# Group sums over the partitions: on VectorE with block transposes, in place of two TensorE matmuls

## What was changed

From batch 2 on, the two matmuls with the matrix `share` are gone, with their uses of the stage banks and the two readings out of PSUM. VectorE turns the 32x32 blocks of the per-partition sums into the first quadrant, sums over 128 values for each group, scales by 1/COUNT (with EPS added for the variance), spreads the result along a row, and turns that block to all four quadrants. The variance is ready at step 0 instead of step 2, the mean at step 6 instead of step 7, and semaphores of their own release the centring and the scaling.

```diff
 AHEAD = [("mean", 0), ("var", 0), ("u", 0), ("u", 1)]
-MIDDLE = {0: [("u", 2)], 1: [("u", 3), ("var", 1)], 2: [("v", 0)], 3: [("v", 1)],
-          4: [("v", 2)], 5: [("u", 0)], 6: [("u", 1)], 7: [("mean", 2), ("v", 3)]}
+MIDDLE = {0: [("u", 2)], 1: [("u", 3)], 2: [("v", 0)], 3: [("v", 1)],
+          4: [("v", 2)], 5: [("u", 0)], 6: [("u", 1)], 7: [("v", 3)]}
...
-        part = sb("part", [P, 2, GROUPS])
+        part = sb("part", [P, 2, Q32])
+        part_t = sb("part_t", [Q32, 2, QUADS, Q32])
+        total = sb("total", [Q32, 2])
+        along = sb("along", [Q32, 2, Q32])
...
             def group_stat(b, which, part_of):
...
-                if not at_once(nb):
-                    mm = pe.matmul(dst, share[:], part[:, int(var), :], start=True, stop=True)
-                elif var:
+                if var:
...
+            def over_partitions(nb, v, dst, done):
+
+                dve.wait_ge(sumsq_done if v else sum_done, nb + 1 if v else summed(nb))
+                for q in range(QUADS):
+                    t = dve.transpose(part_t[:, v, q], part[q * Q32:(q + 1) * Q32, v])
+                t.then_inc(part_turned[v], 1)
+                dve.wait_ge(part_turned[v], nb - 1)
+                dve.tensor_reduce(total[:, v:v + 1], part_t[:, v].rearrange("g q p -> g (q p)"), AX.X, ALU.add).then_inc(total_done[v], 1)
+                dve.wait_ge(total_done[v], nb - 1)
+                dve.tensor_scalar(along[:, v], total[:, v:v + 1].to_broadcast([Q32, Q32]), 1.0 / COUNT, EPS if v else 0.0,
+                                  ALU.mult, ALU.add).then_inc(along_done[v], 1)
+                dve.wait_ge(along_done[v], nb - 1)
+                for q in range(QUADS):
+                    t = dve.transpose(dst[q * Q32:(q + 1) * Q32], along[:, v])
+                t.then_inc(done, 1)
...
             def centre(b, ahead, z, k, part_of):
-                dve.wait_ge(stage_read, stage_use(b, ("mean", ahead), part_of) + 1)
+                if at_once(b + ahead):
+                    dve.wait_ge(stage_read, stage_use(b, ("mean", ahead), part_of) + 1)
+                else:
+                    dve.wait_ge(mean_done, b + ahead - 1)
...
             def batch(b, z, part_of="middle"):
...
                     if s == 0 and not last:
                         sum_squares(b + 1)
+                        over_partitions(b + 1, 1, var_eps, var_done)
...
-                    if s == 2 and not last:
-                        read_var(b, 1, part_of)
...
                     if s == 6 and further:
                         sum_x(b + 2, z)
+                        over_partitions(b + 2, 0, mean, mean_done)
                     if s == 7 and further:
-                        read_mean(b, 2, part_of)
                         centre(b, 2, z, 0, part_of)
```

More of the change, by code:

```diff
@@ L20 @@
 AHEAD = [("mean", 0), ("var", 0), ("u", 0), ("u", 1)]
-MIDDLE = {0: [("u", 2)], 1: [("u", 3), ("var", 1)], 2: [("v", 0)], 3: [("v", 1)],
-          4: [("v", 2)], 5: [("u", 0)], 6: [("u", 1)], 7: [("mean", 2), ("v", 3)]}
+MIDDLE = {0: [("u", 2)], 1: [("u", 3)], 2: [("v", 0)], 3: [("v", 1)],
+          4: [("v", 2)], 5: [("u", 0)], 6: [("u", 1)], 7: [("v", 3)]}
 SLOTS = {"first": {0: [("mean", 1), ("u", 2), ("var", 1)], 1: [("u", 3)], 2: [("v", 0)], 3: [("v", 1)], 4: [("v", 2)],
-                   5: [("u", 0)], 6: [("u", 1)], 7: [("v", 3), ("mean", 2)]},
+                   5: [("u", 0)], 6: [("u", 1)], 7: [("v", 3)]},
          "middle": MIDDLE,
-         "late": {**MIDDLE, 7: [("v", 3)]},
+         "late": MIDDLE,
          "last": {0: [("u", 2)], 1: [("u", 3)], 2: [("v", 0)], 3: [("v", 1)], 4: [("v", 2)], 5: [], 6: [], 7: [("v", 3)]}}
@@ L132, in attention_block @@
         share_mean = sb("share_mean", [P, P])
-        mean = sb("mean", [P, GROUPS])
-        var_eps = sb("var_eps", [P, GROUPS])
+        mean = sb("mean", [P, Q32])
+        var_eps = sb("var_eps", [P, Q32])
         rstd = sb("rstd", [P, GROUPS])
@@ L166, in attention_block @@
         rstd_done = sem("rstd_done")
+        part_turned = [sem(f"part_turned{v}") for v in range(2)]
+        total_done = [sem(f"total_done{v}") for v in range(2)]
+        along_done = [sem(f"along_done{v}") for v in range(2)]
+        mean_done = sem("mean_done")
+        var_done = sem("var_done")
         z_scaled = [sem(f"z_scaled{k}") for k in range(KC)]
@@ L665, in sum_x @@
                 dve.wait_ge(x_in, nb * 16 - 16)
-                dve.tensor_reduce(part[:, 0, :], grouped_sum_view(whole(front[:, z])), AX.XY, ALU.add).then_inc(sum_done, 1)
+                dve.tensor_reduce(part[:, 0, 0:GROUPS], grouped_sum_view(whole(front[:, z])), AX.XY, ALU.add).then_inc(sum_done, 1)
             def sum_squares(nb):
                 dve.wait_ge(squared, nb * KC - KC)
-                dve.tensor_reduce(part[:, 1, :], grouped_sum_view(whole(squares[:])), AX.XY, ALU.add).then_inc(sumsq_done, 1)
+                dve.tensor_reduce(part[:, 1, 0:GROUPS], grouped_sum_view(whole(squares[:])), AX.XY, ALU.add).then_inc(sumsq_done, 1)
+            def over_partitions(nb, v, dst, done):
[12 more added lines that the diff above has]
+                t.then_inc(done, 1)
             def local_stats(nb, k):
@@ L696, in read_mean @@
                 dve.wait_ge(stat_mm, (b + ahead) * 2 + 1)
-                dve.tensor_copy(mean[:], bank_of(("mean", ahead), part_of)[:, 0:GROUPS]).then_inc(stage_read, 1)
+                dve.tensor_copy(mean[:, 0:GROUPS], bank_of(("mean", ahead), part_of)[:, 0:GROUPS]).then_inc(stage_read, 1)
             def centre(b, ahead, z, k, part_of):
-                dve.wait_ge(stage_read, stage_use(b, ("mean", ahead), part_of) + 1)
+                if at_once(b + ahead):
+                    dve.wait_ge(stage_read, stage_use(b, ("mean", ahead), part_of) + 1)
+                else:
+                    dve.wait_ge(mean_done, b + ahead - 1)
                 f = by_group(front[:, z, k, :])
-                dve.tensor_tensor(f, f, over_positions(mean[:]), ALU.subtract).then_inc(centred[k], 1)
+                dve.tensor_tensor(f, f, over_positions(mean[:, 0:GROUPS]), ALU.subtract).then_inc(centred[k], 1)
             def read_var(b, ahead, part_of):
                 dve.wait_ge(stat_mm, (b + ahead) * 2 + 2)
-                dve.tensor_scalar(var_eps[:], bank_of(("var", ahead), part_of)[:, 0:GROUPS], EPS, None, ALU.add).then_inc(stage_read, 1)
+                dve.tensor_scalar(var_eps[:, 0:GROUPS], bank_of(("var", ahead), part_of)[:, 0:GROUPS], EPS, None, ALU.add).then_inc(stage_read, 1)
             def scale_half(k, n):
@@ L835, in first_batch @@
                         sum_x(2, 0)
+                        over_partitions(2, 0, mean, mean_done)
                     if s in (3, 6, 7):
@@ L839, in first_batch @@
                 turned_low(0, 7)
-                read_mean(0, 2, "first")
                 centre(0, 2, 0, 0, "first")
@@ L865, in batch @@
                     stage_read_out(b, s, part_of)
+            dve.memset(part[:], 0.0)
             for k in range(KC):
@@ L923, in centre @@
             def centre(b, ahead, z, part_of, k=1):
-                pool.wait_ge(stage_read, stage_use(b, ("mean", ahead), part_of) + 1)
+                if at_once(b + ahead):
+                    pool.wait_ge(stage_read, stage_use(b, ("mean", ahead), part_of) + 1)
+                else:
+                    pool.wait_ge(mean_done, b + ahead - 1)
                 f = by_group(front[:, z, k, :])
-                pool.tensor_tensor(f, f, over_positions(mean[:]), ALU.subtract).then_inc(centred[k], 1)
+                pool.tensor_tensor(f, f, over_positions(mean[:, 0:GROUPS]), ALU.subtract).then_inc(centred[k], 1)
             def scale_z(b, ahead, z, part_of, blocks=range(KC)):
-                pool.wait_ge(stage_read, stage_use(b, ("var", ahead), part_of) + 1)
-                pool.tensor_tensor(rstd[:], var_eps[:], power[:], ALU.pow).then_inc(rstd_done, 1)
+                if at_once(b + ahead):
+                    pool.wait_ge(stage_read, stage_use(b, ("var", ahead), part_of) + 1)
+                else:
+                    pool.wait_ge(var_done, b + ahead - 1)
+                pool.tensor_tensor(rstd[:], var_eps[:, 0:GROUPS], power[:], ALU.pow).then_inc(rstd_done, 1)
                 pool.wait_ge(rstd_done, b + ahead + 1)
```

## What the kernel has to compute

```python
def _gn(v, G=16, eps=1e-5):
    g = v.reshape(B_, H_, W_, G, C_ // G)      # v is x: (32, 256, 32, 32)
    m = jnp.mean(g, axis=(1, 2, 4), keepdims=True)
    s = jnp.var(g, axis=(1, 2, 4), keepdims=True)
    return ((g - m) / jnp.sqrt(s + eps)).reshape(v.shape)

xf = _gn(x).reshape(b, c, n)                   # b 32, c 256, n 1024
q = Wq xf + bq;  k = Wk xf + bk;  v = Wv xf + bv
content_content = jnp.einsum('bci,bcj->bij', q, k)
content_position = jnp.einsum('cp,bcj->bpj', rel, q)
attention = jax.nn.softmax(content_content + content_position, axis=-1)
out = x + jnp.einsum('bcj,bij->bci', v, attention)
```

## Where the time went without the edit

| what | value |
|---|---|
| median of three runs | 1801.38 us |
| the profiled execution | 1803.78 us, span 1802.0 us |
| granted TensorE clock, mean | 0.997 |
| TensorE matmul busy | 1784.6 us (99%) |
| VectorE busy | 1484.7 us (82%), 1651 instructions |
| ScalarE busy | 1115.9 us (62%) |
| GpSimd busy | 564.9 us (31%) |
| chain that ended last | TensorE 97%, VectorE 1%, issue 1% |
| L352, statistics matmuls of 128x16 | 120, 17.3 us, 220 ns each |
| L388, matmuls of 128x256 | 512, 146.8 us, 287 ns each |
| L779 reciprocal of 128x1 | 256, 158 ns each |
| L697 copy of the mean, L706 reading of the variance | 32 each, 151 and 173 ns each |
| GpSimd waiting for L697, L706 | 62.3 us, 60.8 us |

### One profiled run, no edit

How to read it: one execution, slowest core, us unless ns; L and a number is a source line. 1 busy time by engine, 2 the same in 40 slices (tenths; PEclk the granted TensorE clock), 3 DMA queues, 4 the chain that set the end, 5 groups by cost and what they waited for, 6 DMA issues and landing times.

```text
span 1802.0 us, 25384 instructions
## 1 busy us (share of the span) xinstructions
PE 1784.6 (99%) x8668; PEld 1509.0 (84%) x8668; DVE 1484.7 (82%) x1651; ACT 1115.9 (62%) x1409; POOL 564.9 (31%) x292
## 2 busy tenths in 40 slices
PE   7999999999999999999999999999999999999999
PEld 6788888888888888888888888888888888888888
DVE  6888888888888888888888888888888888888866
ACT  3666666666666656666666666666666666666654
POOL 3233333232332333323333323233233333232310
PEclk8999999999999999999999999999999999999999
DMA  2565445555455554455454545544555445455445
GB/s 68 139 155 137 128 110 154 132 128 140 116 140 129 144 146 120 113 147 144 128 131 117 148 128 136 144 116 128 136 149 134 128 111 154 131 129 142 117 115 129
DMA packets 121078, 236.07 MB, mean 131 GB/s; under 512 B 14048, under 2 KB 14816, under 8 KB 121056
## 3 DMA queue, kind: packets, MB, share of 16 engines
q1 hardware_dynamic: 119968, 235.19, 51.2%
q10 hardware_dynamic: 1088, 0.59, 0.1%
HBM read 67.96 MB, written 33.55 MB: 56 GB/s over the span
## 4 chain that ended last, share of the span: by engine, by line
PE 97%; DVE 1%; issue 1%; POOL 0%; ACT 0%; DMA 0%; ACTq 0%; DVEq 0%; POOLq 0%
PE scores L407 38%; PE sums L429 13%; PE sums L431 12%; PE sums L430 12%; PE stage L388 3%; PE stage L390 3%; PE stage L389 3%; PE stage L373 3%; PE stage L375 3%; PE stage L374 3%; PE stage L352 0%; PE scores L465 0%; PE scores L467 0%; PE scores L466 0%; POOL rstd L930 0%
## 5 line engine op out<-in xcount | busy, mean ns | idle before, releaser
L774 DVE TENSOR_REDUCE neg_max<-scores 128x1 f32<-128x1024 f32 x256 | 312.9, 1222 | 152.1 <-PE scores L407 149.4
L759 DVE TENSOR_TENSOR pt_lo<-pt_raw,pt_hi 128x1024 fp32r<-128x1024 f32 x252 | 381.7, 1514 | 43.1 <-ACT pt_hi L558 40.0
L946 POOL TENSOR_TENSOR u_lo<-u_sum,u_hi 128x512 fp32r<-128x512 f32 x126 | 163.2, 1295 | 769.7 <-ACT u_hi L538 769.7
L429 PE MATMUL sums<-pt_hi,v_hi 128*128 128x512 f32 x1008 | 392.5, 389 | 1.0 <-DVE resid L785 0.8
L431 PE MATMUL sums<-pt_hi,v_lo 128*128 128x512 f32 x1008 | 392.2, 389 | 0.0
L430 PE MATMUL sums<-pt_lo,v_hi 128*128 128x512 f32 x1008 | 392.1, 389 | 0.0
L769 DVE STREAM_TRANSPOSE blocks<-probs 128x1024 f32<-128x1024 f32 x256 | 317.6, 1241 | 87.6 <-ACT probs L571 83.9
L571 ACT ACTIVATE probs<-probs,row_inv 128x1024 f32<-128x1024 f32 x256 | 295.5, 1154 | 128.5 <-DVE row_inv L779 128.5
L565 ACT ACTIVATE probs<-scores,neg_max 128x1024 f32<-128x1024 f32 x256 | 284.6, 1112 | 142.7 <-DVE neg_max L774 141.1
L407 PE MATMUL scores<-z_hi,u_hi 128*128 128x512 f32 x1024 | 321.1, 395 | 2.9 <-DVE z_lo L718 2.9
L407 PE MATMUL scores<-z_lo,u_hi 128*128 128x512 f32 x1024 | 317.4, 391 | 0.0
(11 more groups left out here) (77 smaller groups left out, 2272.2 us busy)
## 6 DMA issues: line engine op xcount, KB each, us to landing
pt_raw<-blocks SPq DMA_DIRECT2D x512, 256.0 KB, 4.7
resid<-in_x SPq DMA_DIRECT2D x64, 512.0 KB, 5.4
out<-resid SPq DMA_DIRECT2D x63, 512.0 KB, 5.3
front<-in_x SPq DMA_DIRECT2D x30, 1024.0 KB, 8.0
front<-in_x SPq DMA_DIRECT2D x4, 512.0 KB, 4.8
out<-resid SPq DMA_DIRECT2D x4, 128.0 KB, 2.0
wq_sb<-in_L_conv_Wq ACTq DMA_DIRECT2D x1, 256.0 KB, 3.0
wk_sb<-in_L_conv_Wk ACTq DMA_DIRECT2D x1, 256.0 KB, 3.9
```

What stands on the lines that cost most here:

```text
L429: pe.matmul(sums[:, c, :], v_hi[:, t, w], pt_hi[:, slot, j, :], start=(t == 0), stop=False)
L759: dve.tensor_tensor(lo, of_tiles(pt_raw[:, h], 2 * quarter), hi.bitcast(F32), ALU.subtract).then_inc(pt_lo_done, 1)
L774: dve.tensor_reduce(neg_max[:, s % 2:s % 2 + 1], scores[s % 2][:], AX.X, ALU.max, negate=True).then_inc(max_done, 1)
L946: pool.tensor_tensor(u_lo[:, m, at], u_sum[:, c % 2, :], u_hi[:, m, at].bitcast(F32), ALU.subtract).then_inc(u_ready, 1)
```

## Measured

The kernel now needs 8.5% more time.

The changed kernel took 1952.88 us (median of four runs, 1951.24 to 1959.54) against 1801.45 us: a ratio of 1.0848, with a 95% interval of 1.0821 to 1.0874. It is 151 us slower, where 32 us were forecast.

The account below looks back on a forecast made before the run. TensorE, busy 99% of the span, was taken as the bound. A 1.7 us stall less 0.44 saved made 1.25 us worse per batch, 36 us over 29 batches, taken as 32: 1833 us, range 1787 to 1862.

Parts of the forecast that it names:

- The size of one sum: VectorE, twice a batch: transposes, a sum and a scaling cost an estimated 1.3 us net of the copy removed.
- the slack: Residual add, before the change: it ended at 914.50, TensorE wanted that bank at 916.96, so VectorE had 2.46 us.
- The collision of the two centrings: GpSimd starts its half of the centring first, while VectorE still has pt_lo to do; VectorE loses about 2.1 us.
- The saving on TensorE: 60 group statistics of two short matmuls removed: about 0.22 us each, 0.44 a batch, 13 us in all.
- The way to the other side: VectorE keeps its place ahead of GpSimd, nothing stalls, only 13 us saved remain: 1788 us; faster was given 0.27.

## Review

### Why the prediction was wrong

The forecast was 1833 us, with a range of 1787 to 1862; 1952.88 us were measured, 151 us more than the kernel before. The main cause is that VectorE makes two sums over the partitions, 2.30 us each, one after the other ahead of the one residual add that TensorE waits for. With the variance's sum alone moved behind that add, the same work took 1825.96 us, 127 us less. The forecast had the direction and the place right: VectorE became late at the residual add of step 1, and TensorE waited for it before the value product of step 2, in every batch. It failed in the size of one term and left another out.

**The size of one sum (failed).** One sum was estimated at 1.3 us net of the copy that it replaces, by letting the small instructions overlap. It measured 2.30 us from the end of the reduction to the next instruction, 2.1 us net of the copy of the mean; the reading of the variance stood behind the add, so that nothing comes off there. Ahead of the add the sums are thus 4.4 us instead of 2.6. Four 32x32 transposes take 0.84 us: 0.20 us each, one after the other. A reciprocal of one element takes 0.157 us, so size hardly matters; it is the count of ten instructions that is paid. The Trainium skill page "VectorE: DVE Perf Modes", section "The TRN2 errata — SBUF-src ops pay a fixed extra latency per instruction", says that each instruction pays a fixed cost; its fitted (N + 151)/0.96 ns, there given for additions, would make 191 ns for 32 elements, an estimate, and the trace is near it with 200. The 1.8 us that were missing are all beyond the slack: TensorE idled 3.33 us in a batch, where 1.7 were forecast.

**The clock (left out).** The prediction priced the stall alone. TensorE idled about 3.33 us in all but the first of 30 batches, and with each of these 29 stalls its granted clock was 0.50, 1.2 GHz instead of 2.4, for a stretch. With unused matmuls in the stall the kernel took 1899.45 us, so the clock makes 53 us of the loss. Had the stall been the 1.7 us that was forecast, this might not have come: stalls up to 1.4 us had none of it in any run.

**The collision of the two centrings (about right).** GpSimd's centring was to start first and VectorE to lose 2.1 us, of which, with the sums, about 1.0 us was to vanish in idle time of VectorE (the sum puts the add at 918.2 where 914.50 + 2.6 + 2.1 would be 919.2). VectorE's centring took 3.10 us instead of 1.22, a loss of 1.9 us, and about 0.9 us vanished: 4.4 + 1.9 - 0.9 are the 5.4 us by which VectorE was later at the add, and 3.7 had been forecast. The Trainium skill page "SBUF — State Buffer", section "Who interferes with whom", has a VectorE instruction with two SBUF inputs and a GpSimd instruction that reads SBUF contend for a shared port, on which the one that issues second waits; the trace agrees (VectorE's centring began at 973.71 and ended 1.08 us after GpSimd's, which ended at 975.73; GpSimd's took 3.14 us, with VectorE's pt_lo busy until 973.72, and 2.15 with VectorE's centring done before it began). How much of the loss belongs to the collision can't be read from one number. With GpSimd made to wait for VectorE, the stall was only 0.7 us shorter, since VectorE's next pt_lo then waited 1.25 us: ScalarE had to square GpSimd's half before it made pt_hi. The time was 54 us shorter, because with stalls of 2.63 us the clock fell in 10 of 30 batches only.

**The saving on TensorE (right).** One pair of matmuls was put at 0.22 us. With the mean alone on VectorE a batch took 56.06 us (from stall to stall) against 55.28 in the kernel before. Its stall cost 0.98 us (0.72 us idle, and 0.26 us for the matmul in front of it to end and the slower first one behind it), so that 0.2 us were saved.

**The way to the other side (did not happen).** The strongest case against the forecast was no stall and 1788 us. It needed VectorE to stay within its slack. Even the variance's sum alone, with no collision, used it up and about 0.3 us more, and gave 1814.91 us. It made VectorE 2.4 us later, and the slack of 2.46 us had been measured to the start of the product, without the 0.13 us from the end of the add to that start and the 0.22 us by which TensorE comes earlier.

Together: a stall of 3.33 us and 0.26 beside it, less 0.44 saved, are 3.15 us in each of 30 batches, 95 us; with 53 us of clock, 148 of the 151 us. The other 3 us stay open.

### What to carry to other kernels

Before work is moved from the engine that is the limit to one with idle time, count the instructions that it becomes (ten small ones here, 2.30 us), and count the delays ahead of each point at which the limiting engine waits, not the share of busy time: alone, the two halves of this change cost 12 and 25 us, and together 151. Moving one of them behind that point, with nothing else changed, brought back 127 us. Where a stall can't be avoided, it can pay to shorten it or to give TensorE something to do in it: here twelve unused matmuls in each brought back 53 us.

### What the runs showed of the hardware that was not expected

TensorE's clock fell with stalls that were only little longer than harmless ones. Stalls of 0.16 to 1.4 us never had a stretch at half clock, nor had six single ones of 2.0 to 2.5 us near the start; of 29 stalls of 2.5 to 2.7 us 10 had one; of 29 of 3.1 to 3.5 us in the changed kernel all had one. The one exception among the long ones is the first stall of the kernel with GpSimd behind VectorE, 3.71 us at 89.97, which had none. A stretch lasted about 3.4 or 6.8 us, and it did not always begin in the stall: after the one that ended at 932.16 us the first four matmuls still ran at full speed, and the clock fell near 933.3, while TensorE was working. The one stall of 3.33 us in the kernel with the variance alone on VectorE had such a stretch too.

A short stall costs TensorE about 0.26 us more than the idle time that the profile shows: the matmul in front of it ends after 0.39 us, where the next would have started after 0.23, and the first one behind it takes 0.49 us instead of 0.39.
